# Graph attention with a dense attention layer behind it: head sums kept in PSUM up to x1, whole-unit casts, and side products ahead of the flips

### What is the reference?

```python
# layer 0, per graph, per head (H=4, D=32)
adj = jnp.where(row_zero, 1e-6, adj_mat)
support = (x @ weight)                          # split into heads
logits = f1 + f2                                # f1 = support.u, f2 = support.v
w = jnp.where(logits >= 0, logits, 0.2 * logits)
masked = einsum('bhik,bkj->bhij', w, adj)
attn = softmax(where(masked != 0, masked, -inf)); attn = where(masked != 0, attn, 0)
out = einsum('bhij,bhjd->bhid', attn, support)  # heads side by side
x1 = layernorm(x + tanh(out + bias + x @ proj_w.T + proj_b))
# layer 1
v, q, k = relu(x1 @ Wv.T + bv), relu(x1 @ Wq.T + bq), relu(x1 @ Wk.T + bk)
h = clip(q @ k.T * adj, 0, 9e13) - 9e15 * (1 - adj)
out = layernorm(x1 + softmax(h) @ v)
```

### What does the change do?

The head sums stay in the PSUM tile `headsT` (called `chain`) from the head scaling through skip, tanh and residual to the centring; the tiles `att`, `pre`, `th` and `y` go. The skip addition moves from GpSimd to VectorE, and so do the two bias additions (of skip and of v), which now read `side` in PSUM; v's relu goes to ScalarE. ScalarE copies only the support half of `sp0` and `sp1`, and no longer `f1`, which VectorE reads from PSUM. The casts of a unit are joined into one of 2048 columns, but for the first unit. TensorE's x1t, q, k, v, f1, sp0 and sp1 run ahead of the flips of their slot, ScalarE's reads of `side` behind the slot's exponential. x1t, q, k and v come a slot earlier, f1 three slots later, tanh, residual and centring one to three slots earlier, and the order on GpSimd is changed.

```diff
-ROUND_AHEAD = {8: (2, 0), 12: (3, 0)}
-ROUND_BEHIND = {4: (1, 0), 5: (1, 1), 8: (2, 1), 12: (3, 1), 16: (H, 0), 18: (H, 1)}
+ROUND = {4: 1, 18: H}
+ROUND_AHEAD = {8: 2, 12: 3}
-ROWSUMS = {5: 0, 6: 1, 11: 2, 12: 3}
-ROW_SCALE = 13
-TANH = 7
-RESIDUAL = 9
-CENTRE = 11
+ROWSUMS = {4: 0, 5: 1, 6: 2, 10: 3}
+ROW_SCALE = 12
+HEAD_SCALE = 2
+TANH = 6
+RESIDUAL = 6
+CENTRE = 9
-WRITE_OUT = 15
+WRITE_OUT = 16
-NEXT_JOBS = {3: "f2", 8: "f1", 9: "sp0", 10: "sp1"}
+NEXT_JOBS = {3: "f2", 9: "sp0", 10: "sp1", 11: "f1"}
-PREV_JOBS = {14: "x1t", 16: "q", 17: "k", 18: "v"}
+PREV_JOBS = {13: "x1t", 15: "q", 16: "k", 17: "v"}
...
+        chain = headsT[:].rearrange("p (b n) -> p b n", b=NB)
...
+                    ahead = t.job.get(s) in ("x1t", "q", "k", "v", "f1", "sp0", "sp1")
+                    if ahead:
+                        side_job(t, t.job[s])
                     for r in t.due_now(s, LAG_T):
                         flip_tile(t, r)
-                    if s in t.job:
+                    if s in t.job and not ahead:
                         side_job(t, t.job[s])
...
-                    op = nc.scalar.copy(into[:, at:at + 2, :], side[:].rearrange("p (b n) -> p b n", b=2))
+                    into = support[t.p] if name[:5] == "first" else support[1 - t.p]
+                    nc.scalar.copy(into[:, at:at + 2, :], side[:].rearrange("p (b n) -> p b n", b=2)[:, :, 0:P])\
+                        .then_inc(s_support, 1)
+                    return
...
+            def relu_v(t):
+
+                act.wait_ge(s_side_read, t.side["v"] + 1)
+                nc.scalar.activation(v_sb[:], v_sb[:], ACT.Relu).then_inc(s_v, 1)
...
-                    if s in t.job and t.job[s] not in DENSE_JOBS.values():
-                        side_out(t, t.job[s])
                     if s == TANH and t.prev:
                         act.wait_ge(s_pre, g)
-                        nc.scalar.activation(th[:], pre[:], ACT.Tanh).then_inc(s_tanh, 1)
+                        nc.scalar.activation(chain, chain, ACT.Tanh).then_inc(s_tanh, 1)
...
                     if t.has_tile(s):
                         exp_tile(t, s)
+                    if s in t.job and t.job[s] in SCALAR_JOBS:
+                        side_out(t, t.job[s])
+                    if t.job.get(s) == "v":
+                        relu_v(t)
...
+            def round_part(unit, h, lo, hi):
+
                 dve.wait_ge(s_logit, NB * unit + hi)
-                nc.vector.tensor_copy(w_hi[h % 2][:, lo:hi, :], w[h % 2][:, lo:hi, :]).then_inc(s_hi, 1)
+                nc.vector.tensor_copy(w_hi[h % 2][:, lo:hi, :], w[h % 2][:, lo:hi, :])\
+                    .then_inc(s_hi, HALVES * (hi - lo) // NB)
...
+            def add_skip(t):
+
+                dve.wait_ge(s_att, t.g)
+                dve.wait_ge(s_side_read, (t.before.side["first_sp1"] if t.g == 1 else t.before.before.side["sp1"]) + 1)
+                nc.vector.tensor_tensor(chain, chain, skip[1 - t.p], ALU.add).then_inc(s_pre, 1)
...
-                nc.vector.tensor_tensor(y[:], x_sb[:], th[:], ALU.add).then_inc(s_y, 1)
+                nc.vector.tensor_tensor(chain, chain, x_sb[:], ALU.add).then_inc(s_y, 1)
...
-                    op = nc.vector.tensor_scalar(x1[:, b, :], y[:, b, :], mean_var[:, b, 0:1], rstd[:, b:b + 1],
+                    op = nc.vector.tensor_scalar(x1[:, b, :], chain[:, b, :], mean_var[:, b, 0:1], rstd[:, b:b + 1],
...
+            def bias_skip(t, name):
+
+                at = 2 * int(name[-1])
+                into = skip[t.p] if name[:5] == "first" else skip[1 - t.p]
+                dve.wait_ge(s_support, t.support[name] + 1)
+                if t.prev:
+                    dve.wait_ge(s_pre, t.g)
+                dve.wait_ge(s_bias, 1)
+                nc.vector.tensor_tensor(into[:, at:at + 2, :], side[:].rearrange("p (b n) -> p b n", b=2)[:, :, P:2 * P],
+                                        bias_row[:].rearrange("p (o n) -> p o n", o=1).broadcast_to([P, 2, P]),
+                                        ALU.add).then_inc(s_side_read, 1)
+
+            def bias_v(t):
+
+                dve.wait_ge(s_side, t.side["v"] + 1)
+                nc.vector.tensor_tensor(v_sb[:], side[:].rearrange("p (b n) -> p b n", b=NB),
+                                        bv_row[:].rearrange("p (o n) -> p o n", o=1).broadcast_to([P, NB, P]),
+                                        ALU.add).then_inc(s_side_read, 1)
...
-                        dve.wait_ge(s_side_read, t.side["f1"] + 1)
+                        dve.wait_ge(s_side, t.side["f1"] + 1)
                         dve.wait_ge(s_rows, 2 * (g + 2))
-                        nc.vector.tensor_tensor(f1[q][:], f1_raw[:], row_scale[q][:].rearrange("p (b o) -> p b o", o=1)
-                                                .broadcast_to([P, NB, H]), ALU.mult).then_inc(s_f1, 1)
+                        f1_raw = side[:, 0:P].rearrange("p (b e) -> p b e", b=NB)[:, :, H:2 * H]
+                        nc.vector.tensor_tensor(f1[q][:], f1_raw, row_scale[q][:].rearrange("p (b o) -> p b o", o=1)
+                                                .broadcast_to([P, NB, H]), ALU.mult).then_inc(s_side_read, 1)
...
                     if s == HEADS and t.prev:
                         scale_heads(t)
+                        add_skip(t)
                     if s in DENSE_JOBS and t.dense:
                         dense_out(t, t.job[s])
-                    if s in ROUND_BEHIND:
-                        round_at(t, ROUND_BEHIND[s])
+                    if t.job.get(s, "")[-3:-1] == "sp":
+                        bias_skip(t, t.job[s])
+                    if t.job.get(s) == "v":
+                        bias_v(t)
+                    if s in ROUND:
+                        round_at(t, ROUND[s])
...
-                    pool.wait_ge(s_skip, g)
-                    pool.wait_ge(s_att, g)
-                    if due(g - 1):
-                        pool.wait_ge(s_tanh, g - 1)
-                    nc.gpsimd.tensor_tensor(pre[:], att[:], skip[q], ALU.add).then_inc(s_pre, 1)
+                    inverse_std(mean_var, var_eps, rstd, s_stats, s_eps, s_rstd, g)
...
-                    nc.gpsimd.tensor_tensor(v_sb[:], v_sb[:],
-                                            bv_row[:].rearrange("p (o n) -> p o n", o=1).broadcast_to([P, NB, P]),
-                                            ALU.add).then_inc(s_vb, 1)
-                    pool.wait_ge(s_vb, g)
-                    nc.gpsimd.tensor_scalar(v_sb[:], v_sb[:], 0.0, None, ALU.max).then_inc(s_v, 1)
```

More of the change, by code:

```diff
@@ L65 @@
 FOLD_STEPS = 6
-NEXT_JOBS = {3: "f2", 8: "f1", 9: "sp0", 10: "sp1"}
+NEXT_JOBS = {3: "f2", 9: "sp0", 10: "sp1", 11: "f1"}
 DENSE_JOBS = {4: "o0", 5: "o1", 6: "o2", 7: "o3"}
-PREV_JOBS = {14: "x1t", 16: "q", 17: "k", 18: "v"}
+PREV_JOBS = {13: "x1t", 15: "q", 16: "k", 17: "v"}
 FIRST_JOBS = {0: "f2", 1: "f1"}
-SECOND_JOBS = {4: "first_sp0", 5: "first_sp1", 7: "f2", 8: "f1", 9: "sp0", 10: "sp1"}
+SCALAR_JOBS = ("f2", "x1t", "q", "k", "sp0", "sp1", "first_sp0", "first_sp1")
+SECOND_JOBS = {4: "first_sp0", 5: "first_sp1", 7: "f2", 9: "sp0", 10: "sp1", 11: "f1"}
 class Turn:
@@ L97, in __init__ @@
         self.side = {name: self.side_base + i for i, name in enumerate(self.job.values())}
+        supports = [name for name in self.job.values() if name[-3:-1] == "sp"]
+        base = before.support_end if before else 0
+        self.support = {name: base + i for i, name in enumerate(supports)}
+        self.support_end = base + len(supports)
         self.base = before.base + NB * before.dense + H * NB * before.heads if before else 0
@@ L177, in build @@
         row_scale = [sb(f"row_scale{i}", [P, NB]) for i in range(2)]
-        f1_raw = sb("f1_raw", [P, NB, H])
         f1 = [sb(f"f1_{i}", [P, NB, H]) for i in range(2)]
@@ L203, in build @@
         head_scale = sb("head_scale", [P, NB, H])
[L204 to L207, removed]
         stats = sb("stats", [P, NB, 6])
@@ L268, in build @@
         s_lo = sem("w_lo_ready")
-        s_f1 = sem("f1_ready")
+        s_support = sem("support_copied")
         s_bias = sem("bias_row_ready")
@@ L275, in build @@
         s_recip = sem("recip_steps")
-        s_skip = sem("skip_ready")
         s_pre = sem("pre_ready")
@@ L283, in build @@
         s_x1 = sem("x1_ready")
-        s_vb = sem("v_biased_ready")
         s_v = sem("v_ready")
@@ L402, in head_values @@
                 if due(t.g - 1):
-                    pe.wait_ge(s_att, t.g - 1)
+                    pe.wait_ge(s_x1, t.g - 1)
                 for b in range(NB):
@@ L492, in side_out @@
                     op = nc.scalar.copy(f_rows[:], side[:, 0:P])
[L493 to L496, removed]
                 elif name == "x1t":
@@ L502, in side_out @@
                     op = nc.scalar.activation(kT[:], side[:], ACT.Relu, bias=bk_col[:, 0:1])
-                elif name == "v":
-                    op = nc.scalar.copy(v_sb[:], side[:].rearrange("p (b n) -> p b n", b=NB))
                 else:
```

(90 more changed lines are left out.)

### Where does the old version spend its time?

How to read it: one execution, slowest core, us unless ns; L and a number is a source line. 1 busy time by engine, 2 the same in 40 slices (tenths; PEclk the granted TensorE clock), 3 DMA queues, 4 the chain that set the end, 5 groups by cost and what they waited for, 6 DMA issues and landing times. The chain is left out here.

```text
span 980.0 us, 16018 instructions
## 1 busy us (share of the span) xinstructions
PE 911.8 (93%) x5080; PEld 684.2 (70%) x5080; DVE 779.8 (80%) x1724; ACT 705.6 (72%) x1504; POOL 502.3 (51%) x340
## 2 busy tenths in 40 slices
PE   3999999999999999999999999999999999999965
PEld 2767777685877768687776867777686777858633
DVE  3576789798888979888897988879798887978734
ACT  4687786778777687787768778776876877686622
POOL 2455545465554646555564655556356464645311
PEclk8899999999999999999999999999999999999977
DMA  2233011202122021212202121210222112000000
GB/s 80 81 86 78 31 46 35 74 26 68 55 65 46 12 86 36 66 49 74 47 12 73 49 66 46 76 46 12 73 51 65 46 56 62 16 12 12 12 11 11
DMA packets 63348, 47.76 MB, mean 49 GB/s; under 512 B 2721, under 2 KB 53025, under 8 KB 63265
## 3 DMA queue, kind: packets, MB, share of 16 engines
q1 hardware_dynamic: 62832, 46.15, 17.0%
q10 hardware_dynamic: 432, 0.59, 0.2%
HBM read 41.55 MB, written 5.18 MB: 48 GB/s over the span
## 5 line engine op out<-in xcount | busy, mean ns | idle before, releaser
L817 POOL TENSOR_TENSOR w_lo<-w,w_hi 128x1024 fp32r<-128x1024 f32 x126 | 301.1, 2390 | 305.4 <-DVE w_hi L651 305.4
L375 PE MATMUL score<-adj_r,w_hi 128*128 128x512 f32 x1024 | 316.1, 430 | 11.9 <-DVE w_lo L654 6.7
L375 PE MATMUL score<-adj_r,w_lo 128*128 128x512 f32 x1024 | 282.1, 397 | 0.0
L524 ACT ACTIVATE prob<-neg_h,neg_max 128x512 f32<-128x512 f32 x256 | 184.3, 720 | 123.2 <-DVE neg_max L625 122.5
L615 DVE TENSOR_SCALAR zero_pen<-score 128x512 bf16<-128x512 f32 x256 | 175.1, 684 | 106.4 <-PE score L375 104.7
L535 ACT COPY probT<-flip 128x512 f32<-128x512 f32 x320 | 184.1, 576 | 74.6 <-PE flip L394 74.4
L375 PEld LDWEIGHTS score<-adj_r,w_hi 128*128 128x128 f32 x1024 | 179.3, 190 | 68.6 <-issue 26.9
L375 PEld LDWEIGHTS score<-adj_r,w_lo 128*128 128x128 f32 x1024 | 193.0, 188 | 46.9
L394 PEld LDWEIGHTS flip<-ident,prob 128*128 128x128 f32 x1280 | 158.7, 141 | 83.6 <-issue 33.0
L625 DVE CUSTOM_DVE_ANT_0 neg_h<-score,zero_pen 128x512 f32<-128x512 f32 x256 | 177.1, 692 | 33.8 <-issue 0.5
L394 PE MATMUL flip<-ident,prob 128*128 128x128 f32 x1280 | 192.5, 273 | 11.6 <-ACT probT L535 11.2
(11 more groups left out here) (78 smaller groups left out, 827.9 us busy)
## 6 DMA issues: line engine op xcount, KB each, us to landing
adj_sb<-in_adj SPq DMA_DIRECT2D x15, 1024.0 KB, 5.8
f_all<-f_rows_dram SPq DMA_DIRECT2D x60, 256.0 KB, 9.5
xT_sb<-in_xT SPq DMA_DIRECT2D x16, 256.0 KB, 3.0
x_sb<-in_x SPq DMA_DIRECT2D x16, 256.0 KB, 2.8
out<-out_sb SPq DMA_DIRECT2D x16, 256.0 KB, 2.5
f_rows_dram<-f_rows SPq DMA_DIRECT2D x15, 64.0 KB, 1.5
adj_sb<-in_adj ACTq DMA_DIRECT2D x2, 256.0 KB, 6.4
adj_sb<-in_adj SPq DMA_DIRECT2D x2, 256.0 KB, 7.1
```

The lines of the kernel that those rows point to most:

```text
L375: mm = nc.tensor.matmul(score[s % RING][:], part[:, b, i * P:(i + 1) * P], adj_r[t.p][:, b, :], start=(part is w_hi[k] and b == 0), stop=( ...
L524: op = nc.scalar.activation(prob[s % RING][:], neg_h[s % RING][:], ACT.Exp, scale=-1.0, bias=neg_max[t.p][:, i, h:h + 1], accum_out=sums[t ...
L817: nc.gpsimd.tensor_tensor(w_lo[h % 2][:, part, :], w[h % 2][:, part, :], w_hi[h % 2][:, part, :].bitcast(F32), ALU.subtract).then_inc(s_lo, 1)
```

### How fast was the old version?

| What | Value |
|---|---|
| Time, median of 3 runs | 983.36 us (982.18 to 983.47) |
| The profiled execution | 981.86 us, span 980.0 us |
| TensorE busy (matmul) | 911.8 us, 93% |
| VectorE busy | 779.8 us, 80% |
| ScalarE busy | 705.6 us, 72% |
| GpSimd busy | 502.3 us, 51% |
| TensorE idle, 0 to 50 us | 17.2 us of 50 |
| TensorE idle, 500 to 562 us (about one turn) | 1.8 us of 62 |
| TensorE idle, 930 to 980 us | 20.9 us of 50 |

### Did it help?

Run time went up by 3.5%.

The changed kernel took 1016.76 us (1015.72 to 1019.01) against 983.26 us: ratio 1.0346, 95% interval 1.0327 to 1.0365. It is slower by 33.5 us.

A forecast was written before the change was run, and what follows sets the result against it. The prediction took TensorE as the bound in a steady turn, its products unchanged, so that only waits and the run's start and end could gain. +42 - 25 - 4 = +13 gave 996 us, range 956 to 1010.

The forecast's parts named there:

- The second support product and f1 wait for the tile: Side tile, 14 turns: second support product waits about 1.7 us, f1 about 1.3; 3 us a turn, 42 us.
- The chain of VectorE's two passes, exponential, half a copy and bias: From the end of the slot's scores to the freed side tile: 1.6, 0.9, 0.35 and 0.5, some 3.4 us without queue.
- The lag of 1.5 us that was put on VectorE: VectorE, with more work ahead of the side tile's chain, was put about 1.5 us behind there.
- Earlier x1 and products ahead of the flips take away most of the 25 us: TensorE's waits of k on q's copy (13.8 us) and flips on an earlier copy (11.2) mostly go: -25 us.
- The shorter x1 chain saves 4 us at the end: End of the run, where x1's transposes waited 6.3 us once: the shorter chain saves about 4 us.
- The way to the other side: VectorE and ScalarE run without lag, both new waits under 0.3 us: about 957 us; faster by over 0.2% given 0.37.

### Why was the prediction wrong?

The main cause of the measured slowdown is that ScalarE reads the side tile behind the exponential of its slot; TensorE's side products ahead of the flips make it worse. With the reads alone put back the changed kernel took 948.8 us in place of 1016.8, and TensorE's four recurring waits on that tile fell from 62.6 to 4.3 us; with TensorE's order alone put back it took 977.1 us; with both, 942.9 us. The two orders alone, put into the old kernel, made it 5.7% slower.

The prediction was 996 us, in the right direction and at 40% of the size (13 of 33.5 us); the range ended at 1010.

- *The second support product and f1 wait for the tile.* Right. Forecast were 1.7 and 1.3 us a turn, measured 1.57 (in the turn looked at) and 0.96; with f1's 2.2 us of before taken off this is +36.0 us over the whole span where +42 was forecast. The chain of VectorE's two passes, exponential, half a copy and bias is what the trace shows. The lag of 1.5 us that was put on VectorE is there too, but about 1.0 us of it is VectorE's (in the turn looked at the slot's scores end at 512.57 and its first pass begins at 513.61) and 0.5 us is ScalarE's, which had logits ahead of the exponential. VectorE's bias addition has a small part in it: with the addition left out the kernel still took 1010.1 us.
- *Earlier x1 and products ahead of the flips take away most of the 25 us that k and the flips waited.* This is the step that failed. The flips' wait did go (11.2 to 1.8 us), but k still waited 12.2 us, and v, which had hardly waited, another 12.2: k, v and the flips together 26.2 us where they had 25.8. The prediction charged the late read to the support product and f1 alone; ScalarE's reads of q and of k stand behind the exponential in the same way, and were put at nothing without a reason. It looked at the products' place in TensorE's queue and not at what then stands behind them. A product that waits ahead of the flips holds up the flips; ScalarE's next instruction is the copy of the flipped tile; behind it come logits, exponential and only then the read that frees the tile for the next product. One round of this ring takes 4.22 us from k to v, and 3.14 with the products behind the flips. With the copies of flipped tiles moved a slot later, so that the ring is open, both waits went (0.8 us each in the whole run), and from q to v a turn took 1.9 us less; the kernel still took 1016.8 us, as the dense slots then took 1.53 us a turn more and the end 3.7 us. The saving itself was there to be had: with both orders put back, k, v and the flips wait 5.7 us together. The rest of the change takes the 25 us away, and the two orders bring them back.
- *The shorter x1 chain saves 4 us at the end.* It saved 1.8 us, from the last turn's head values to the end (49.2 to 47.4).
- *Not forecast:* the head values wait 3.9 us more in all, and in the first turn a product waits 4.8 us for a bias addition; against this, the head scores wait 8.2 us less, mostly for the parts of the logits.
- *The way to the other side.* The prediction gave 957 us if the new waits of the second support product and f1 both stayed small. With the reads put back the kernel took 948.8 us: the rest of the change is a gain of 41 us (984.1 to 942.9 with both orders back), and the two orders cost 74 us (942.9 to 1016.8).

What makes up this gain of 41 us, part by part, was not tried. In the profile with both orders put back TensorE is idle for 43.3 us (940.3 of span less 897.0 busy) where it was idle for 68.2 before, and busy for 897.0 us where it was 911.8, with the same 5080 matmul instructions: 25 us of the gain are idle time and 15 us are shorter busy time, and no run tells where the 15 us come from. So equal busy time before and after the change, 911.8 and 912.0 us, does not mean that the busy time is fixed. That q waits 1.7 us a turn when the orders are put into the old kernel was seen, and its cause not tested.

### What carries over to other kernels?

Where engines hand a single buffer to and fro, write down the order of instructions on each side and look for a ring: what an instruction holds up while it waits, and whether its own release stands behind that. The read that frees the only buffer belongs early in its engine's slot, even if that engine then waits for the product: here that gained 68.0 us with the products ahead of the flips and 34.2 us with them behind. Moving the products earlier gained nothing in any run here: it cost 5.9 us with the reads early and 39.7 us with the reads late. Busy time saved on engines that do not bound the kernel says nothing about its time: here VectorE lost 88 us of work and the kernel became 33.5 us slower.

### What did the runs show of the hardware?

Some VectorE operations that ran beside GpSimd in the old kernel took up to thirteen times as long as without it. Two groups of the old kernel (busy us, mean ns of one):

```profile
L773 DVE TENSOR_TENSOR f<-f_raw,row_scale 128x16 f32<-128x16 f32 x16 | 31.4, 1963 | 2.0 <-DVE row_scale L769 0.5
...
L672 DVE SCALAR_TENSOR_TENSOR head_scale<-neg_max,recip 128x16 f32<-128x16 f32 x16 | 27.8, 1734 | 0.6
```

and their counterparts in the changed kernel:

```profile
L800 DVE TENSOR_TENSOR f<-side,row_scale 128x16 f32<-128x16 f32 x16 | 2.8, 174 | 1.7
...
L680 DVE SCALAR_TENSOR_TENSOR head_scale<-neg_max,recip 128x16 f32<-128x16 f32 x16 | 4.8, 300 | 0.6
```

The f1 multiplication of 16 columns took 175 ns at least and 2242 ns in the median before: in one turn it began at 507.51 us, while GpSimd's subtraction ran from 507.34 to 509.72, and ended with it at 509.75. In the changed kernel it takes 173 to 176 ns every time, but there GpSimd is idle while it runs (one of the 16 apart, at whose end an operation of GpSimd begins). The head scale has the same operands as before and takes 175 ns in the median; it now mostly runs when GpSimd is idle, and the one time it ran beside the subtraction it took 2182 ns. So these two groups do not tell whether an operand in PSUM helps. VectorE's bias addition, with its first operand, `side`, in PSUM, does:

```profile
512.34 4.71 POOL L851 TENSOR_TENSOR w_lo<-w,w_hi 128x1024 fp32r<-128x1024 f32 x2 [2.73 <-DVE w_hi L649]
...
516.72 0.42 DVE L741 TENSOR_TENSOR xw<-side,bias_row 128x256 f32<-128x256 f32 x1 [1.59 <-ACT xw L505]
...
521.16 0.42 DVE L741 TENSOR_TENSOR xw<-side,bias_row 128x256 f32<-128x256 f32 x1 [1.31 <-ACT xw L505]
```

The first of these began while GpSimd's subtraction was running, the second while GpSimd was idle, and both took 0.42 us; so it is in all 14 turns where the first one meets the subtraction. The Trainium skill, SBUF — State Buffer, section "SBUF: two separate sides", says that VectorE and GpSimd share a pair of ports, held for a whole instruction, which a VectorE operation with two SBUF inputs needs when the GpSimd operation reads SBUF; the trace agrees, as the multiplication with two SBUF inputs ended with GpSimd's subtraction after 2.24 us, and the addition with one was not held up. What these stretched operations cost the old kernel in time was not tried.
